# Another order in each round of a cross-attention block: row maxima in turns with moments, a transposition between token scores, denominators behind the turned maxima

### What is the reference?

```python
def _L0_xattn_ref(q, k, v, mask, Wq, bq, Wk, bk, Wv, bv, Wo, bo):   # 16 heads of 16
    qh, kh, vh = (_split_heads(z) for z in (q @ Wq.T + bq, k @ Wk.T + bk, v @ Wv.T + bv))
    scores = jnp.einsum('bhqd,bhkd->bhqk', qh, kh) / np.sqrt(D_K)
    scores = jnp.where(mask[:, None, :, :] == 0, -1000000000.0, scores)
    probs = jax.nn.softmax(scores, axis=-1)
    ctx = jnp.einsum('bhqk,bhkd->bhqd', probs, vh)
    concat = ctx.transpose(0, 2, 1, 3).reshape(q.shape[0], -1, HIDDEN)
    return concat @ Wo.T + bo

def _L0_ffn_ref(hidden_states, Wr, br, W1, W2):                      # 8 experts, one for each token
    x = hidden_states.reshape(-1, h)
    route = jax.nn.sigmoid(x @ Wr + br)
    max_prob, max_ind = jnp.max(route, axis=1, keepdims=True), jnp.argmax(route, axis=1)
    for e in range(n_experts):
        mask = (max_ind == e)[:, None]
        out = out + mask * (jax.nn.gelu(x @ W1[e], approximate=False) @ W2[e])
    return (out * max_prob).reshape(b, s, h)

# x is (4, 1024, 256), ctx_1024 is (4, 64, 256), W1 is (8, 256, 1024), W2 is (8, 1024, 256), all float32
x = x + jnp.tanh(g_xattn[0]) * _L0_xattn_ref(_layernorm(x), ctx_1024, ctx_1024, mask, ...)
x = x + jnp.tanh(g_ffn[0]) * _L0_ffn_ref(_layernorm(x), ...)
```

### Which lines change?

In every round but the ninth and tenth:

- VectorE takes the maxima of quarters 1, 2 and 3 of block `a` between the moments of the four quarters of block `c` (and the slots of `d`). Before, quarters 0, 1 and 2 came in a row, then all the moments, then quarter 3.
- TensorE turns the first-sum rows of `c` after the token scores of quarter 0, where they stood after those of quarter 1. Quarter 1 follows, then the contexts of `b`, then quarter 2, the logits and quarter 3.
- The denominators of `b` (second half) go from behind the contexts to behind the turned maxima.
- ScalarE's copies of these denominators and contexts (`sums(b, 1)`) go from behind the first-sum copies to behind the copy of the maxima.

```diff
 # ScalarE, step
                         x1_copy(c)
-                    if b is not None:
+                    if b is not None and n is None:
                         sums(b, 1)
...
                     if last:
                         logits_copy(c)
+                    if b is not None and n is not None:
+                        sums(b, 1)
                     if n is not None:
                         xn_copy(n, 1)
 # VectorE
-                def norm2_stats_and_slots(c, d):
+                def norm2_stats_and_slots(c, d, a=None):
+                    def among(t):
+                        if a is not None:
+                            maxes(a, t)
...
                     stats(0)
                     if d is not None:
                         sch.add(dve.tensor_tensor(rsel[:], rk[:], onehot[:, 0:T, :], ALU.mult))
+                    among(1)
                     stats(1)
                     if d is not None:
                         sch.sync()
                         sch.add(dve.tensor_reduce(slot_f[:], rsel[:], AX.X, ALU.add))
+                    among(2)
                     stats(2)
...
                         dve.tensor_copy(slot[d.h][:], slot_f[:]).then_inc(s["slot_ready"], 1)
+                    among(3)
                     stats(3)
...
                         maxes(a, 0)
                         if table:
                             early_ends()
-                        maxes(a, 1)
-                        if table:
+                            maxes(a, 1)
                             early_places()
-                        maxes(a, 2)
-                        if table:
+                            maxes(a, 2)
                             early_table()
                             maxes(a, 3)
-                    norm2_stats_and_slots(c, d)
+                    norm2_stats_and_slots(c, d, None if table else a)
                     if c is not None:
                         mean2(c)
-                    if a is not None and not table:
-                        maxes(a, 3)
 # TensorE, step
+                    last = n is None and a is not None
                     if a is not None:
                         token_scores(a, 0)
+                    if last:
                         token_scores(a, 1)
                     if c is not None:
                         turn_x1(c)
-                    if a is not None:
+                    if a is not None and not last:
+                        token_scores(a, 1)
+                    if last:
                         token_scores(a, 2)
-                    last = n is None and a is not None
                     if b is not None:
                         contexts(b, 1)
-                    if b is not None and not last:
+                    if b is not None and a is None:
                         denominators(b, 1)
+                    if a is not None and not last:
+                        token_scores(a, 2)
                     if c is not None and not last:
                         logits(c)
...
                     if last:
                         logits(c)
+                    if b is not None and n is not None:
+                        denominators(b, 1)
                     if n is not None:
                         turn_x(n, 1)
```

### What does the profiler show before the change?

One profiled execution on the slowest core, in us unless ns is written; L12 is line 12 of the kernel. 1 busy time (PEld: TensorE's weight loads), 2 busy tenths in 40 slices (PEclk: granted clock), 3 DMA queues, 4 the chain that ended last, 5 costly groups with the idle time before them and its releaser, 6 DMA issues.

```text
span 474.6 us, 8678 instructions
## 1 busy us (share of the span) xinstructions
PE 436.9 (92%) x3054; PEld 342.9 (72%) x3054; DVE 378.8 (80%) x705; ACT 301.4 (64%) x471; POOL 200.4 (42%) x197
## 2 busy tenths in 40 slices
PE   4898999999989999789999999999999999999991
PEld 3443555555545554458899999989999999899991
DVE  3766979899999898998769869778878697788860
ACT  4446656565656553356469777887787778877850
POOL 6494316181828180643753522241332224424231
PEclk9999999999999999999999999999999999999997
DMA  7347030413112020495576967849848678496400
GB/s 193 118 128 252 4 111 1 113 45 113 56 57 91 0 91 7 150 291 192 179 237 222 315 211 229 287 153 337 269 142 306 208 246 284 146 354 227 124 14 11
DMA packets 56331, 77.26 MB, mean 163 GB/s; under 512 B 9162, under 2 KB 47179, under 8 KB 56288
## 3 DMA queue, kind: packets, MB, share of 16 engines
q1 hardware_dynamic: 52272, 65.51, 42.6%
q0 software_dynamic: 4016, 11.20, 6.7%
HBM read 65.50 MB, written 11.77 MB: 163 GB/s over the span
## 4 chain that ended last, share of the span: by engine, by line
PE 73%; DVE 16%; ACT 5%; issue 3%; DMA 1%; SPq 0%; POOL 0%; ACTq 0%; DVEq 0%; POOLq 0%
PE O L1780 14%; PE S L1745 9%; PE T L1745 8%; PE S L1547 6%; PE X L1432 5%; DVE smax L1043 5%; PE S L1758 4%; PE S L1476 3%; DVE w_l L1329 3%; ACT w_h L904 2%; PE O L1432 2%; PE O L1528 2%; PE S L1478 2%; DVE h_l L1351 2%; PE T L1506 2%
## 5 line engine op out<-in xcount | busy, mean ns | idle before, releaser
L728 POOL DMA_INDIRECT out<-o,o_idx x35 | 72.0, 2058 | 144.9 <-DVE o L1365 123.9
L1780 PE MATMUL O<-w_h,h_h 128*128 128x256 f32 x280 | 82.0, 293 | 0.0
L1780 PE MATMUL O<-w_l,h_h 128*128 128x256 f32 x280 | 79.1, 283 | 0.0
L1780 PE MATMUL O<-w_h,h_l 128*128 128x256 f32 x280 | 79.1, 283 | 0.0
L1334 DVE TENSOR_TENSOR w_l<-w_raw,w_h 128x2048 fp32r<-128x2048 f32 x21 | 48.1, 2291 | 8.9 <-ACT w_h L909 8.8
L1053 DVE RECIPROCAL rden<-den 128x512 f32<-128x512 f32 x16 | 53.6, 3348 | 0.8
L1780 PEld LDWEIGHTS O<-w_h,h_h 128*128 128x128 f32 x280 | 53.5, 191 | 0.6 <-DVE h_l L1351 0.2
L1780 PEld LDWEIGHTS O<-w_l,h_h 128*128 128x128 f32 x280 | 53.6, 191 | 0.3
L1780 PEld LDWEIGHTS O<-w_h,h_l 128*128 128x128 f32 x280 | 53.4, 191 | 0.0
L1043 DVE TENSOR_REDUCE smax<-S 128x8 f32<-128x512 f32 x64 | 41.2, 686 | 11.9 <-PE S L1478 11.6
L1329 DVE TENSOR_TENSOR w_l<-w_raw,w_h 128x2048 fp32r<-128x2048 f32 (+1 forms) x22 | 48.1, 2188 | 1.6 <-ACT w_h L904 1.6
(11 more groups left out here) (259 smaller groups left out, 1154.3 us busy)
## 6 DMA issues: line engine op xcount, KB each, us to landing
w_raw<-W SPq DMA_DIRECT2D x46, 1024.0 KB, 7.5
g<-bins SPq DMA_DIRECT2D x16, 260.0 KB, 2.7
xt<-x SPq DMA_DIRECT2D x8, 512.0 KB, 3.7
pay<-x SPq DMA_DIRECT2D x8, 512.0 KB, 5.2
bins<-padding POOLq DMA_DIRECT2D x2, 1170.0 KB, 9.8
mi<-mask SPq DMA_DIRECT2D x8, 128.0 KB, 3.9
miT<-maskT SPq DMA_DIRECT2D x8, 128.0 KB, 4.6
g<-bins SPq DMA_DIRECT2D x7, 130.0 KB, 7.1
```

What stands on the lines that cost most here:

```text
L728: pool.indirect_dma_start(out=out_rows, out_offset=bass.IndirectOffsetOnAxis(ap=o_idx[b.h][:, t:t + 1], axis=0), in_=o_sb[b.h][:, t, :], i ...
L1780: mm = pe.matmul(O[t][:, 0:H], hh[b.h][:, f, z], ww[b.h][:, f, :], start=(f == 0 and n == 0), stop=(f == FC - 1 and n == 2))
```

### How long did it take before?

| | before |
|---|---|
| median of 3 runs | 476.05 us |
| the profiled execution, its time | 476.37 us |
| its span in the profile | 474.6 us |
| PE (TensorE) busy | 436.9 us, 92% |
| DVE (VectorE) busy | 378.8 us, 80% |
| ACT (ScalarE) busy | 301.4 us, 64% |
| POOL (GpSimd) busy | 200.4 us, 42% |
| granted TensorE clock, mean | 0.994 of full |

### What was expected?

VectorE and TensorE together were taken to bound a round of about 24 us. Five rounds at 0.7 us (3.5) plus 0.4 us in the third gave 476.05 - 3.9 = 472.15, rounded to 472.2 us, range 470.2 to 474.8.

### What happened to the run time?

New time over old: 1.0155, so slower.

The changed kernel takes 483.59 us, the median of 4 runs (482.86 to 483.94), against 475.92 us before (4 runs, 475.69 to 476.10). The ratio is 1.0155, with a 95% interval of 1.0143 to 1.0167: 7.7 us slower, where 3.9 us less was forecast.

The account below looks back on a forecast made before the run.

Parts of the forecast that it names:

- Order changes, nothing is removed, and VectorE and TensorE hold the round together: Steady rounds: each takes about 24 us, held by VectorE and TensorE together; the change only reorders work.
- VectorE's two gaps, 0.87 us, go, and 0.7 us of each round is kept in five rounds: Fourth to eighth rounds: moments behind each quarter fill VectorE's waits for scores of 0.29 and 0.58 us, saving 3.5 us.
- The moment at which the last maxima were to end, 140.8 us: VectorE's fourth quarter in a steady round: ends 1.4 us earlier than 142.2 us, with about 0.9 us of moments behind.
- The third round has only the moved denominators, which bring 0.4 us: Third round: only the denominators' move acts there, adding 0.4 us to the gain of the five full rounds.
- Both engines are busy almost without a break behind that point, so a gain there is kept: From the next key scores to the next token scores: VectorE and TensorE stay busy, so the smaller gain, 0.7 us, remains.
- The named danger, ScalarE's copies between the maxima and the queries: ScalarE: three copies, some 1.8 us, might delay queries 1 us in five rounds, giving 477.5 us; slower overall had chance 0.08.
- the denominators fill the wait behind the turned maxima: TensorE: 1.04 us of denominators fill the wait for the copied maxima; next key scores come 0.8 us earlier.

### Why was the prediction wrong?

**The main cause.** The change made the kernel 7.7 us slower because VectorE's new order puts the moments of the second norm last in the round, and in GpSimd's list the work on these moments stands ahead of the keys. In three rounds GpSimd places the keys of the next batch. Measured from ScalarE's copy of the turned row maxima, which comes once in a round, they were done 2.2 us later than before, and TensorE stood still 1.58 us ahead of the key scores, three times. With nothing but the placing of the keys moved ahead of the work that awaits the moments, the changed kernel took 476.58 us and not 483.59, so 7.0 us hang on that one wait and on what follows it.

**What the 7.0 us are made of.** The key scores started 3.13 us behind the copy of the maxima in these rounds, and 1.30 us with the keys moved: 3 x 1.83 = 5.5 us. One of the three rounds got shorter by just this, from 25.84 to 24.00 us. In the two others TensorE's granted clock had been at its lower level, 1.2 GHz, for 3.4 us soon after the wait; the eight query matmuls, which take 3.63 us at the full clock, took 4.46 us in the first. These rounds got shorter by 3.34 and 2.39 us, 1.5 and 0.6 us more than the wait explains. In the second the two kernels also differ in what GpSimd's bias addition does to VectorE (a step held for 1.42 us against one for 1.97), so the 0.6 us are not the price of the clock alone. The three sum to 7.6 us, as the spans of the two profiles differ; by the medians it is 7.0. No run had the wait without the low clock in these two rounds, so this division is read from the traces. The Trainium skill, in "TensorE: Matmul & The Clock Gate", Part 1, says that the clock follows how busy TensorE has recently been. The trace agrees in two rounds, with a wait of some 1.6 us each; in the third the same wait was followed by no fall.

**Order changes, nothing is removed, and VectorE and TensorE hold the round together.** This step failed. It looked at two engines, and what the new order does to a third was never asked. GpSimd is busy 42% of the time and idle for 9 us ahead of the moments, which looks like slack; but it idles there because it waits for them, and what it does next is awaited by TensorE. In the kernel before, the keys ended 0.07 us ahead of the end of the copy of the maxima in one of these rounds and 0.2 us behind it in the other two, and there the key scores already began 0.35 us late: the margin was used up. A delay of 2.2 us had nowhere to go.

**VectorE's two gaps, 0.87 us, go, and 0.7 us of each round is kept in five rounds.** The direction was right and the size was not. With the keys moved and the bias addition cut to a quarter in both kernels, a round took 23.04 us in the new order and 23.49 in the old, 0.45 us less, in four rounds. The waits for scores did not go: those of 0.29 and 0.58 us became 0.25 and 0.41 us. The longer one comes of the contexts, 1.07 us of TensorE, which now stand between the scores of quarters 1 and 2. From the first maxima to the reciprocals VectorE took 7.92 us and not 8.07, 0.15 us less where 0.7 was forecast; the other 0.3 us came behind the reciprocals, where ScalarE began the router's exponential 0.04 us behind VectorE's step before it and no longer 0.31. From key scores to key scores the five rounds gained 0.31, 0.42, 0.46, 0.45 and 0.42 us, 2.1 us where 3.5 were forecast. The moment at which the last maxima were to end, 140.8 us, is also 0.2 us late by the prediction's own terms (142.2 - 0.7 - 0.9 = 140.6); no term of its total hangs on it.

**The third round has only the moved denominators, which bring 0.4 us.** This step failed too. The contexts moved in this round as well, ahead of the scores of quarter 2, and there they had to wait for the last exponentials: they took 2.22 us and not 1.07, and VectorE waited 2.06 us for the scores behind them, where its longest such wait had been 1.75. The round has no moments that could go behind the last maxima, so these did not come earlier: their copy came 0.3 us later in the round, and the key scores, with the denominators now in between, another 0.7 us. The round took 12.56 us and not 11.58, 1.0 us more. In the two kernels with GpSimd out of the way it is 12.64 against 11.59 us. So of the 2.1 us that the five full rounds gain there, this round takes back 1.05, and the new order enters it 0.3 us later; the whole kernels are at 472.99 and 473.72 us, less apart than the intervals can tell.

**Both engines are busy almost without a break behind that point, so a gain there is kept.** It was not kept. GpSimd's addition of the output bias, 2.36 us long, stands late in the list that now starts later, and in four rounds it held a small step of VectorE. In two rounds the step behind the router's exponential, 0.18 to 0.38 us otherwise, took 1.97 us, to the end of the addition (107.41 + 2.36 = 109.77 us; the step ended at 109.81); in two others the addition of the router's bias took 1.42 and 1.39 us and not 0.19. The kernel before had this as well, but milder: 0.83 to 0.86 us in three rounds and 1.37 us in one. With only a quarter of GpSimd's addition done the changed kernel with the keys moved took 3.6 us less, and the old order with the keys moved 2.0 us less. The Trainium skill, in "SBUF — State Buffer", section "Who interferes with whom", says that VectorE and GpSimd share a pair of ports, that VectorE needs it for an instruction with two inputs in SBUF and for one in a mode that uses both read ports, and that in such a mode the later of the two engines is blocked for the whole instruction of the earlier. The trace agrees on the blocking: the step behind the exponential began 0.43 us behind the addition and ended 0.04 us behind its end.

**The named danger, ScalarE's copies between the maxima and the queries.** It did not come about. With the keys in time the queries followed the key scores at once, 3.3 us behind the copy of the maxima. The step that the denominators fill the wait behind the turned maxima was right, but only together with VectorE's new order: with VectorE's order put back alone TensorE waited 10.6 us in five rounds for the last maxima, against 2.4 us before the change, and the kernel took 486.4 us; with VectorE's new order alone it waited 8.2 us in three rounds for the keys, and took 494.1 us.

### What carries over to other kernels?

Before a piece of work is moved later on one engine, look for whoever waits for it, on all engines, and follow that engine's list to its end: a long idle time "until" this very result is a dependence and no slack. Where a list mixes tasks that wait for a late result with tasks that need only old data, put the latter first; here that is four operations of 0.4 us and 7 us of the kernel. Each half of this reordering alone lost more (10 and 18 us) than the whole (8 us), so a change of this kind is tried whole and in parts.

### What did the runs show of the hardware?

- A wait of 1.58 us by TensorE, in a program that keeps it otherwise busy, was twice followed by some 3.4 us at 1.2 GHz, and once not. What made the difference is not shown. Where TensorE waited 2.7 us at the same place, in the kernel with VectorE's new order alone, some 6.8 us at 1.2 GHz followed in two rounds and 3.4 us in one.
- A VectorE operation of 128x32 elements with one input, 0.18 us by itself, took 1.97 us beside a GpSimd addition of 128x1024 elements, and 0.34 us when that addition was 128x256. One with two inputs, 0.19 us by itself, took 0.83 to 1.42 us. Whatever their length, these ended 0.03 to 0.06 us behind GpSimd's addition. VectorE's moments of 128x256 elements, begun 0.05 us behind the same addition, took the 0.42 us that they take elsewhere.
